# The attention stage of a transformer block: a loop of groups, and the same groups written out

## The diff under test

All eight bodies are written out one behind the other, each with `it` a plain number, on all five engines. The 15 draining slots and everything else stay as they are.

```diff
 def over_groups(eng, slot):
 
-    for g in range(BODY):
-        slot(0, g)
-    with eng.Fori(1, BODIES - 1) as it:
+    for it in range(BODIES):
         for g in range(BODY):
             slot(it, g)
-    for g in range(BODY):
-        slot(BODIES - 1, g)
     for g in range(LAG):
         slot(BODIES, g)
```

## The program it belongs to

```python
h = _layernorm(x) * (1 + ca) + sa                       # x: 32 x 256 x 128
# attention, 16 heads of width 8, window of 128 in both directions
q, k, v = (h @ W.T + b).reshape(b, H, s, D)             # for Wq, Wk, Wv
scores = where(mask, q @ k.T, 0.0) * scale
x = x + ga * (softmax(scores) @ v)
h = _layernorm(x) * (1 + cb) + sb
# eight experts, the two best of each token, hidden width 512
gate = softmax(h @ w_gate.T);  cw = top_k(gate, 2)
y = sum over the chosen e of cw[e] * (gelu(h @ W1[e] + b1[e]) @ W2[e] + b2[e])
x = x + gb * y
```

## Where the time went without the edit

| | before |
|---|---|
| median of 3 runs | 1290.58 us (1287.94 to 1296.56) |
| profiled execution, its own time | 1292.85 us |
| span of the profile | 1291.1 us |
| instructions in the profile | 38758 |
| PE busy | 1134.5 us (88%) |
| DVE busy | 914.1 us (71%) |
| ACT busy | 714.3 us (55%) |
| POOL busy | 673.3 us (52%) |
| granted TensorE clock, mean | 0.957 |
| instruction queues q8 and q14 | 99 and 57 packets, 1.62 and 0.47 MB |

### Its profile

The page is one execution under the profiler, slowest core; times in us unless marked ns, Lnnn a source line. Parts: engine busy times, 40 slices in busy tenths (PEclk is TensorE's granted clock), DMA queues, the critical chain, the costliest instruction groups (busy, mean ns, idle before and its releaser), DMA issues. The chain is left out here.

```text
span 1291.1 us, 38758 instructions
## 1 busy us (share of the span) xinstructions
PE 1134.5 (88%) x12098; PEld 888.0 (69%) x12098; DVE 914.1 (71%) x3054; ACT 714.3 (55%) x1779; POOL 673.3 (52%) x1015
## 2 busy tenths in 40 slices
PE   1599999989979989997997999999349999999977
PEld 0477777766767767776775777767238888888852
DVE  6677888968869886886987889878354555554525
ACT  1256766656656665665665666666324555555520
POOL 7013455546545564664555555566734555555530
PEclk9799999989989998998998999999769999999989
DMA  1337432313324132241423234221153222222238
GB/s 38 53 63 197 80 63 78 70 42 65 60 55 89 47 67 48 65 84 44 73 48 61 52 86 70 41 59 46 34 174 101 66 72 68 66 71 63 67 108 307
DMA packets 239652, 98.12 MB, mean 76 GB/s; under 512 B 142240, under 2 KB 227816, under 8 KB 239496
## 3 DMA queue, kind: packets, MB, share of 16 engines
q1 hardware_dynamic: 228488, 73.86, 27.2%
q0 software_dynamic: 8704, 17.97, 4.0%
q10 hardware_dynamic: 2304, 4.20, 0.8%
HBM read 47.50 MB, written 31.70 MB: 61 GB/s over the span
## 5 line engine op out<-in xcount | busy, mean ns | idle before, releaser
L640 POOL TENSOR_SCALAR_AFFINE_SELECT probs<-probs 128x512 f32<-128x512 f32 x128 | 81.5, 637 | 313.6 <-ACT probs L1207 313.6
L718 POOL DMA_INDIRECT y_token<-y_out,dest x144 | 157.5, 1093 | 140.4 <-issue 79.0
L979 DVE TENSOR_REDUCE row_max<-pS1b 128x2 f32<-128x512 f32 x256 | 174.4, 681 | 58.7 <-PE pS1b L1368 56.4
L979 DVE TENSOR_REDUCE row_max<-pS1a 128x2 f32<-128x512 f32 x256 | 175.3, 685 | 48.2 <-PE pS1a L1368 44.8
L1207 ACT ACTIVATE probs<-pS2b 128x512 f32<-128x512 f32 x256 | 154.2, 602 | 81.8 <-PE pS2b L1377 81.5
L1365 PE MATMUL pS1a<-k_diag,q_pack 128*128 128x256 f32 x512 | 129.6, 333 | 40.4 <-issue 27.6
L1207 ACT ACTIVATE probs<-pS2a 128x512 f32<-128x512 f32 x256 | 154.4, 603 | 2.6 <-PE pS2a L1377 1.8
L1530 PEld LDWEIGHTS pO<-w_ring,hidT 128*128 128x128 f32 x1152 | 135.8, 192 | 20.0 <-issue 19.2
L656 POOL DMA_INDIRECT x_expert<-h_rows,row_i x128 | 130.1, 1017 | 34.8 <-issue 34.5
L1530 PE MATMUL pO<-w_ring,hidT 128*128 128x128 f32 x1152 | 145.0, 279 | 2.7 <-DVE y_sum L1141 2.1
L1398 PE MATMUL pO<-probs,v_slot 128*32 128x256 f32 x2048 | 136.9, 385 | 0.0
(11 more groups left out here) (235 smaller groups left out, 2644.4 us busy)
## 6 DMA issues: line engine op xcount, KB each, us to landing
k_diag<-k_pack SPq DMA_DIRECT2D x64, 256.0 KB
xs<-x_expert SPq DMA_DIRECT2D x72, 130.0 KB, 2.3
fin_y<-y_token SPq DMA_DIRECT2D x16, 512.0 KB, 5.9
x_in<-in_L_attn_x_dram SPq DMA_DIRECT2D x16, 256.0 KB, 3.3
v_rows<-xn SPq DMA_DIRECT2D x16, 256.0 KB, 2.3
v_slot<-v_rows SPq DMA_DIRECT2D x32, 128.0 KB, 6.6
x_res<-in_L_attn_x_dram SPq DMA_DIRECT2D x32, 128.0 KB
experts<-in_L_ffn_W_dram SPq DMA_DIRECT2D x16, 256.0 KB, 4.7
```

Of the source, the lines that this page charges most:

```text
L640: pool.affine_select(out=pr[:, :, P:2 * P], in_=pr[:, :, P:2 * P], compare_op=ALU.is_ge, fill=0.0, base=0, pattern=[[0, HG], [-1, P]], cha ...
L718: pool.indirect_dma_start(y_token[:, :], bass.IndirectOffsetOnAxis(ap=dest[:, (u - 1) % SU, k:k + 1], axis=0), y_out[:, (u - 1) % 2, k, :] ...
L979: dve.tensor_reduce(row_max[:, g % 2, h, :], pS1[h % 2][:, :].rearrange("p (k j) -> p k j", k=NBLK), AX_X, ALU.max).then_inc(s_red, 1)
```

## Forecast, written ahead of the run

It took TensorE to bound the kernel where the change acts. From 1290.6 us it subtracted 31 for five jumps and 2 for registers, giving 1257.6, near 1257 us, 8 times in 10 between 1246 and 1270.

## On the chip

The edit saved 2.7% of the run time.

| | before | changed |
|---|---|---|
| median | 1289.54 us (4 runs, 1287.94 to 1296.56) | 1256.31 us (4 runs, 1253.12 to 1259.47) |
| span of the profile | 1291.1 us | 1257.7 us |
| instructions in the profile | 38758 | 35028 |
| PE busy | 1134.5 us (88%) | 1101.8 us (88%) |
| granted TensorE clock, mean | 0.957 | 0.968 |

The ratio is 0.9728, with a 95% interval of 0.9687 to 0.977: the changed kernel is faster by 33 us. The same kernel timed a second time beside the kernel before gave 1254.06 us against 1288.45 us, a ratio of 0.9738 (0.9693 to 0.9783). The changed kernel's trace lacks the records of 123 of its 12098 matmuls, so its PE busy time reads somewhat low.

What follows compares the result with a forecast made beforehand.

Steps and rivals of the forecast that it cites:

- TensorE bounds the stage: Attention loop, clear of its edge: TensorE is busy 85.72 of 90 us, ScalarE 59.63, GpSimd 52.34, at clock 1.00.
- A jump costs 6.2 us, and five cost 31: Loop's jumps back: a chunk takes 57.8 us with one, 51.6 without; removing all five saves about 31 us.
- All of it lies on the path, as every engine starves behind TensorE: At the loop's jumps back: the whole 31 us counts, since the other engines starve behind TensorE.
- Constants for registers are worth little, say 2 us: Waits in the loop: constants replace registers, saving an estimated 2 us, as TensorE is busy 95% between jumps.
- The later stages only start earlier: Stages after attention: they begin earlier and are otherwise unchanged; no time of their own in the sum.
- Straight code is fed in time: Written-out bodies: no stall for instructions, since the 51.6 us chunk already crosses from the loop into straight code.
- The rival: Written-out bodies: long code is fetched ahead worse, each of eight stalls 6 us or more, about 1305 us; slower 0.03.

## Afterwards

### Why the prediction was right in its figure, and wrong in two of its terms

The prediction was 1257 us, and the kernel took 1256.31 us. It was a sum of 31 us for five jumps and 2 us for registers. That the figure came so close is in part luck, as is shown below. The main cause is shown. The loop's jump back to the head of a long body makes TensorE stand still; that it lacks instructions then is argued from their fetches, below. Each of the five jumps showed two idle times that wait for nothing, 2.9 to 3.3 and 2.0 to 2.6 us long, and the chunk with it took 58.26 us in the mean where a clean one took 51.92. With everything written out no such idle time is left, and every full chunk takes 51.3 us.

**TensorE bounds the stage.** Right. Before and after, it was busy for 95% and 94% of a stretch of 90 us clear of any jump, more than any other engine.

**A jump costs 6.2 us, and five cost 31.** Right, and measured at 31.7 us. Reading the price from the period of a whole chunk was what made it good, as it holds two things: the standstill and the low clock behind it. At the jump whose idle times are 2.92 and 2.49 us, the standstill cost 4.8 us net of the two short waits that the changed kernel has there, and the matmuls behind it, up to the value projection, took 5.75 us in place of 4.34. Over the five jumps the second part was 1.3 to 2.7 us, and the granted clock in the six microseconds behind them was 0.50 to 0.73 in the mean. With TensorE alone written out, two stalls of 1.83 and 2.08 us, one with the clock at 1.00 behind it and one at 0.50, cost their chunks 1.8 and 4.8 us, so close to 3 us went with the low clock. The two chunks that the price was read from both lay on the low side: 57.8 us is the cheapest of the five with a jump, and the clean one of 51.6 us ran out of the loop into code with constants, where the clean chunks inside took 51.92. That difference was also a first sign of what constants are worth. With two jumps in place of five (two bodies a pass) the kernel took 1276.07 us, with each jump at 8 us. With loops of a single pass, which have the branch instructions but no jump back, and constants in place of registers, it took 1251.43 us.

**All of it lies on the path, as every engine starves behind TensorE.** Right for the kernel before, but behind it stood a second stall. With TensorE alone written out the kernel took 1270.18 us: VectorE then stood 2.8 to 3.1 us at its own jump, TensorE waited 1.8 to 2.1 us for it, and a chunk with a jump took 2.8 us more in the mean. With VectorE written out as well it took 1256.02 us, and with all engines but TensorE written out 1286.68 us, with the full price of 6.6 us a jump. So the jumps of TensorE and VectorE run side by side, the longer one is paid, and both have to go. Taking away TensorE's alone gives 18 us and not 32, and taking away all but TensorE's gives 2.

**Constants for registers are worth little, say 2 us.** This term was mis-sized. They gave 0.64 us a chunk, 7 us over the eleven chunks in the loop. The argument looked at how busy TensorE was, and missed that the engines which feed it do register arithmetic between their instructions, while TensorE has a wait of about 1 us for VectorE in every chunk, and shorter ones. With all but TensorE written out a clean chunk took 51.35 us; with TensorE alone it took 51.85; with VectorE added, 51.46. So VectorE's list gives about 0.4 us of the 0.64, TensorE's own less than 0.1, and the other three the rest. In one clean chunk TensorE's waits for VectorE fell from 2.20 to 1.87 us, which is half of the gain; where the other half shows wasn't found.

**The later stages only start earlier.** This failed in the profiled execution by about 6 us. The attention stage gained 39.4 us, the span 33.4. The expert stage took 299.8 us in place of 297.5 and the last stage 44.2 in place of 41.0. The last stage fell back to 40.3 us when the same kernel ran again, so that part was the draw of one execution. The expert stage stayed at 300.4 us, with a scatter that landed late. It has the same code in all kernels and took 294.7 to 301.2 us among them, so 2 us of it can't be laid to the change with certainty. This loss of 6 us and the 5 us that constants gave beyond the estimate nearly cancelled. The figure came out closer than its terms were, and that is luck.

**Straight code is fed in time.** Right. The rival was that a long run of instructions stalls where a short one does not, for about 1305 us. The changed kernel has no idle time of that kind in 700 us of straight code, and it fetched less: the queue q8, which brings instructions, moved 86 packets in place of 99. At a jump the fetch can be seen, here in two short windows of the kernel before, 368 to 370 us and 372 to 374 us, in which TensorE's idle times in front of the matmuls at 372.30 and 375.37 begin (columns: queue, packets, MB, share):

```profile
q8 instruction: 1, 0.02, 3.4%
q14 instruction: 1, 0.01, 1.0%
...
q8 instruction: 1, 0.02, 4.1%
```

One packet of 0.02 MB of q8 stands in each of the two windows, while the mean is one in 13 us (99 in 1291 us). The trace doesn't name the engine that a packet is for, but the packet counts of the runs do. These rows are of the kernels with all engines but TensorE written out, with two bodies a pass, and with TensorE alone written out:

```profile
q8 instruction: 99, 1.62, 0.5%
q8 instruction: 93, 1.52, 0.5%
q8 instruction: 86, 1.41, 0.5%
```

The count follows TensorE's list and no other. In the attention stage TensorE jumps back five times where it is 99, twice where it is 93, and never in the five kernels where it is 86, whether the other engines loop or not. So five jumps fetch 13 packets more and two fetch 7. That the standstill is the wait for these packets fits their place in time, but isn't shown whole: 3.4% of the time of 16 engines in 2 us is 1.1 us for the first packet, and the idle time is 2.92 us. The Trainium skill, on its page "Runtime: NRT & Kernel Launch", section "Instruction fetch mechanics", says that instructions are fetched ahead in sequence in blocks, and that a taken branch to code outside what is held has to wait for a fetch of its target. The two idle times, the two packets, the packet counts and the free branches of the loops with a single pass agree with it.

The length of the body seems to matter for the same reason, though no length in between was tried. The expert stage has a loop too, of four short steps, and it shows no price. A window of 60 us in the kernel before, with busy time by engine:

```profile
1000.00:1060.00 60.00, 59.85 (x401) 52.31 (x400) 31.58 (x123) 32.73 (x92) 35.19 (x32) 1.00 0.25 66
```

With 72 steps in some 290 us, four steps take about 16 us, so this window holds three or four jumps back, and TensorE was idle for 0.15 us in it.

### What to carry to other kernels

Look for idle times put down to "issue" that come once a pass, at the first instruction of a loop's body, and price them by the period with a jump against the period without one, since the slow clock behind the stall is part of the bill. If the body is long, write it out or make fewer and longer passes, and do it for every engine on or near the path: the next engine's stall is hidden behind the first and shows once that is gone. Count register arithmetic on the engines that feed the bound one, even where that one looks busy all the time.

### What the runs showed of the hardware

A jump back over a body of sixteen groups, about 1,270 matmul records of TensorE, held TensorE up for 5.4 to 5.7 us, in two parts with a single matmul between them, and brought 13 more instruction packets over five jumps; over a body twice as long it was 6.7 to 6.8 us. Behind each of the five jumps the granted clock fell to 0.50 for a time, 0.50 to 0.73 in the mean of six microseconds. VectorE stood 2.8 to 3.1 us at its own jump. Jumps over four short steps, and the branches of loops that make a single pass, cost nothing that the traces show. That the stall has two parts was not expected, nor that of two stalls of about 2 us one is followed by a clock of 1.00 and the other by 0.50, at a price of 3 us. Neither was it that a loop known to make a single pass is built with constants in place of its variable, so that TensorE executes 141 register instructions in place of 580.
